# Attention pairs that run on over the borders of batches, and a final normalisation in chunks of four tiles

**Profile.** The page is one execution under the profiler, slowest core; times in us unless marked ns, Lnnn a source line. Parts: engine busy times, 40 slices in busy tenths (PEclk is TensorE's granted clock), DMA queues, the critical chain, the costliest instruction groups (busy, mean ns, idle before and its releaser), DMA issues.

```text
span 3932.8 us, 94590 instructions
## 1 busy us (share of the span) xinstructions
PE 3525.5 (90%) x23736; PEld 2935.7 (75%) x23736; DVE 2578.9 (66%) x9370; ACT 2737.2 (70%) x6685; POOL 1801.7 (46%) x2086
## 2 busy tenths in 40 slices
PE   7999999999999699999889998998999898999994
PEld 5787877878778587777777777777777777777773
DVE  4555555656556577777777777777777777777773
ACT  5565655756556587777778777777777777777772
POOL 0000000000000376676667666676667666766671
PEclk9999999999999799999999999999999999999997
DMA  2010000100000100000000000000000000000000
GB/s 102 27 40 30 34 34 27 40 28 38 30 31 36 49 3 2 3 10 24 7 4 7 26 8 4 7 26 7 4 3 12 23 4 3 8 26 7 4 4 14
DMA packets 62423, 78.53 MB, mean 20 GB/s; under 512 B 30135, under 2 KB 42037, under 8 KB 60981
## 3 DMA queue, kind: packets, MB, share of 16 engines
q1 hardware_dynamic: 62004, 74.13, 5.5%
HBM read 24.85 MB, written 1.05 MB: 7 GB/s over the span
## 4 chain that ended last, share of the span: by engine, by line
PE 64%; DVE 11%; issue 11%; ACT 9%; POOL 3%; ACTq 1%; DMA 1%; DVEq 0%; SPq 0%; POOLq 0%; PEldq 0%; PEld 0%
PE bank L1273 8%; PE bank L1257 7%; PE bank L1343 7%; PE bank L1326 6%; PE bank L410 6%; PE bank L1187 4%; PE bank L1264 4%; PE bank L1189 4%; PE bank L1188 4%; PE bank L1334 4%; PE bank L1318 3%; PE bank L402 3%; DVE turns L1067 3%; ACT qk_raw L857 2%; DVE ssum L1072 2%
## 5 line engine op out<-in xcount | busy, mean ns | idle before, releaser
L465 ACT ACTIVATE p_e<-s_m,row_min 128x128 f32<-128x128 f32 (+2 forms) x2560 | 953.2, 424 | 40.9 <-issue 19.9
L426 DVE CUSTOM_DVE_ANT_0 s_m<-bank,mask_l,q_neg 128x128 f32<-128x128 f32 (+1 forms) x1536 | 500.3, 363 | 343.1 <-PE bank L1326 329.5
L474 ACT ACTIVATE p_t<-bank 128x256 f32<-128x256 f32 (+2 forms) x1024 | 464.1, 453 | 316.9 <-PE bank L1264 252.8
L694 POOL TENSOR_TENSOR rinv<-sfl,neg_half 128x8 f32<-128x8 f32 x384 | 684.3, 1782 | 0.0
L426 DVE CUSTOM_DVE_ANT_0 s_m<-bank,mask_w,sink_g 128x128 f32<-128x128 f32 (+1 forms) x1024 | 388.2, 415 | 441.5 <-PE bank L1257 437.6
L1343 PE MATMUL bank<-v_both,p_t 128*128 128x65 f32 x4608 | 616.3, 270 | 68.1 <-DVE o_n L451 68.0
L1343 PEld LDWEIGHTS bank<-v_both,p_t 128*128 128x128 f32 x4608 | 581.6, 193 | 91.1 <-issue 87.6
L495 POOL TENSOR_TENSOR row_sink<-row_min,rows_b 128x4 f32<-128x4 f32 x256 | 51.0, 199 | 1161.3 <-DVE row_min L426 1161.3
L1326 PE MATMUL bank<-f_arena 128*128 128x256 f32 (+1 forms) x1536 | 513.9, 417 | 43.4 <-ACT f_arena L878 32.3
L692 POOL TENSOR_TENSOR r_s<-turns 128x512 f32<-128x512 f32 x384 | 528.2, 1376 | 30.7
L1063 DVE TENSOR_TENSOR turns<-qk_raw,cos_s 128x512 f32<-128x512 f32 x384 | 302.3, 787 | 272.5 <-ACT qk_raw L857 270.9
(11 more groups left out here) (148 smaller groups left out, 7137.6 us busy)
## 6 DMA issues: line engine op xcount, KB each, us to landing
w_stage<-wr_arena SPq DMA_DIRECT2D x40, 384.0 KB, 2.6
raw<-in_wqkv SPq DMA_DIRECT2D x7, 1536.0 KB, 6.0
w_stage<-wr_arena SPq DMA_DIRECT2D x40, 256.0 KB, 2.3
w_stage<-wg_arena SPq DMA_DIRECT2D x24, 384.0 KB, 2.6
w_stage<-wg_arena SPq DMA_DIRECT2D x24, 256.0 KB, 2.3
wo_l<-in_wo_l SPq DMA_DIRECT2D x12, 256.0 KB, 2.8
f_in<-x_cur SPq DMA_DIRECT2D x24, 128.0 KB
f_in<-x_cur SPq DMA_DIRECT2D x24, 127.0 KB
```

The lines of the kernel that those rows point to most:

```text
L426: nc.vector.tensor_tensor_reduce(out=s_m[:, t, e * w:(e + 1) * w], in0=bank[B_S[t]][:, e * w:(e + 1) * w], in1=mask, scale=scale(t, head), ...
L465: last = nc.scalar.activation(p_e[:, t, o:o + w], s_m[:, t, e * w:(e + 1) * w], ACT.Exp, bias=row_min[:, c:c + 1], scale=-1.0)
L474: nc.scalar.activation(p_t[:, t, 0:2 * (pad + w)].rearrange("p (e n) -> p e n", e=2)[:, :, 0:w], bank[B_T[t]][:, 0:2 * (pad + w)].rearrang ...
L694: nc.gpsimd.tensor_tensor(rinv[:, buf, :], sfl[:, buf, :], neg_half[:, 0:HC], ALU.pow).then_inc(lp_inv.sem, 1)
```

**Old kernel.**

| what | value |
|---|---|
| median of 3 runs | 3943.82 us (3936.27 to 3948.56) |
| the profiled execution's own time | 3934.61 us |
| its span in the profile | 3932.8 us |
| TensorE matmul / weight load busy | 3525.5 us (90%) / 2935.7 us (75%) |
| VectorE, ScalarE, GpSimd busy | 2578.9 us (66%), 2737.2 us (70%), 1801.7 us (46%) |
| mean granted clock of TensorE | 0.967 |
| chain that ended last, by engine | PE 64%, DVE 11%, issue 11%, ACT 9%, POOL 3% |
| first attention, from its first x transpose to the meeting of the engines | 25.97 to about 1320.3 us |
| the same copy of x (ScalarE, line 795), first and eighth batch | 26.7 and 1162.0 us |
| last VectorE sum of the last feed-forward, start | 3900.18 us |

**Task.**

```python
def attn(x, Wq, bq, Wk, bk, Wv, bv, Wo, bo, sinks):      # H = 64, HK = 8, HD = 64, WINDOW = 128
    q = (x @ Wq.T + bq).reshape(B, S, H, HD).transpose(0, 2, 1, 3)
    k = jnp.repeat(heads(x @ Wk.T + bk), H // HK, axis=1)
    v = jnp.repeat(heads(x @ Wv.T + bv), H // HK, axis=1)
    scores = jnp.where(allowed, q @ k.T * HD ** -0.5, -1e30)
    probs = softmax(concat([scores, sink], -1))[..., :-1]
    return merge(probs @ v) @ Wo.T + bo

def ffn(x, ...):
    for i in range(6):
        x = attn_layer(shift_tokens(x), Wqkv[i], q_scale[i], k_scale[i], Wo[i]) + x
        x = ffn_layer(shift_tokens(x), ln_g[i], ln_b[i], W1[i], b1[i], W2[i], b2[i]) + x
    return x

x = layernorm(x + attn(x, ...))
x = layernorm(x + ffn(x, ...))
```

**Modification.** Four things. The batches are unrolled by two, and the groups are of kinds: "first" and "last" (fill and drain of the pipeline, now once for all batches), "head" (first group of a later batch), "turn" (last group of a batch but the last) and "mid". In a "turn" group the next batch's x transposes lie at step 3, its K and Q projections at steps 4 to 6 and its V projections at steps 5 and 7, through bank 1; V has two buffers. In a "head" group the sum of the finished batch lies at step 3, its statistics at step 4 and its normalisation at step 6, and bank 7 is zeroed at step 4; GpSimd copies the result to `x_cur` in place of ScalarE. The key projections go through bank 1 in the groups that don't turn. The final normalisation is cut into four chunks of four tiles: chunks 0 to 2 are summed beside the last feed-forward, and chunk 3 follows it; there is one store a chunk, and the engines no longer meet before it.

In the diff "..." also stands for removed lines, which the kernel above shows.

```diff
         v_both = sb("v_both", [P, TT * max(KV, LH) * VW])
-        v_a = v_both[:, 0:TT * KV * VW].rearrange("p (t g d) -> p t g d", t=TT, g=KV)
+        v_a = v_both[:, 0:2 * TT * KV * VW].rearrange("p (z t g d) -> p z t g d", z=2, t=TT, g=KV)
...
+        A_TURN = ((0, 3, 0), (2, 4, 0), (4, 0, 1), (5, 1, 1), (6, 2, 1))
+        AX_AT, AV_AT = 3, (5, 7)
+        AZ_AT, AS_AT, AN_AT = 3, 4, 6
+        def all_batches(eng, batch):
+            batch(0, 0, True, False)
+            with eng.Fori(0, NB // 2 - 1) as n:
+                batch(n * 2 + 1, 1, False, False)
+                batch(n * 2 + 2, 0, False, False)
+            batch(NB - 1, 1, False, True)
+        def all_groups(eng, first, last, body):
+            body(0, 0, "first" if first else "head")
+            with eng.Fori(0, KV // 2 - 1) as j:
+                body(j * 2 + 1, 1, "mid")
+                body(j * 2 + 2, 0, "mid")
+            body(KV - 1, 1, "last" if last else "turn")
+        def a_side(i, kind):
+            return [(n, ahead) for step, n, ahead in (A_TURN if kind == "turn" else A_SIDE)
+                    if step == i and not (ahead and kind == "last")]
+        def key_bank(kind, ahead):
+            return B_P if kind == "turn" and ahead else B_R
...
                     nc.scalar.activation(o_t[:, p % 2, :], o_turned, ACT.Copy).then_inc(a.o_sb.sem, 1)
...
+        def sinks_pool(pool, it, pairs, sink_of):
...
-            end_phase(sp, 2)
             o_v = out.rearrange("b (t p) d -> p (b t) d", p=P)
-            with sp.Fori(0, NB) as b:
-                sp.wait_ge(n_out.sem, n_out.after(b, 1))
-                sp.dma_start(o_v[:, bass.ds(b * TT, TT), :], x_cur[:, bass.ds(b * TT, TT), :]).then_inc(out_done.sem, 16)
-            sp.wait_ge(out_done.sem, 16 * NB)
+            for c in range(FC):
+                sp.wait_ge(n_out.sem, n_out.after(c, 1))
+                sp.dma_start(o_v[:, c * FT:(c + 1) * FT, :], x_cur[:, c * FT:(c + 1) * FT, :]).then_inc(out_done.sem, 16)
+            sp.wait_ge(out_done.sem, 16 * FC)
...
             pool.wait_ge(ld_x.sem, 16)
...
+            def keep_x(b):
                 pool.wait_ge(xt_ps.sem, xt_ps.after(b, 0))
                 settle(pool)
...
+                nc.gpsimd.tensor_copy(x_in[:, :, :], x_cur[:, bass.ds(b * TT, TT), :]).then_inc(xin_ready.sem, 1)
+            def keep_rows_a(b):
+                pool.wait_ge(z_done.sem, z_done.after(b, 0))
+                settle(pool)
+                nc.gpsimd.tensor_tensor(x_bo[:, :].rearrange("p (t d) -> p t d", d=DM), x_cur[:, bass.ds(b * TT, TT), :],
+                                        bo_b[:, :].unsqueeze(1).broadcast_to([P, TT, DM]), ALU.add).then_inc(xbo_ready.sem, 1)
+            def replace_x(b):
+                pool.wait_ge(ln_done.sem, ln_done.after(b, 2))
+                settle(pool)
+                nc.gpsimd.tensor_copy(x_cur[:, bass.ds(b * TT, TT), :], x_mid[:, bass.ds(b * TT, TT), :]).then_inc(cur_done.sem, 1)
+            def sink_pair(g):
+                return lambda p: sink_b[:, bass.ds(g * GH + 2 * p, 2)].unsqueeze(1).broadcast_to([P, 2, 2])
+            def batch(b, par, first, last):
+                it = b * KV
+                if not last:
+                    keep_x(b + 1)
+                sinks_pool(pool, it, range(3), sink_pair(0))
+                if not first:
+                    pool_rstd(pool, TT, var_done, b - 1, mom_done)
+                    keep_rows_a(b)
+                sinks_pool(pool, it, range(3, GP), sink_pair(0))
+                if not first:
+                    replace_x(b - 1)
+                with pool.Fori(1, KV) as g:
+                    sinks_pool(pool, it + g, range(GP), sink_pair(g))
+            keep_x(0)
+            keep_rows_a(0)
+            all_batches(pool, batch)
+            pool_rstd(pool, TT, var_done, NB - 1, mom_done)
+            replace_x(NB - 1)
             end_phase(pool, 1)
             nc.gpsimd.memset(v_l[:, :, :, HD:VW], 1.0).then_inc(zeros.sem, 1)
...
             lo_part(L * FC - 1)
...
+            for c in range(FC):
+                tiles = slice(c * FT, (c + 1) * FT)
+                pool_rstd(pool, FT, n_var, c, n_mom, n_moments[:, tiles, :], n_rstd[:, 0, tiles], n_rstd[:, 1, tiles])
         @block.scalar
...
             act.wait_ge(ld_small.sem, N_SMALL)
...
+            def keep_xt(b):
                 act.wait_ge(xt_ps.sem, xt_ps.after(b, 1))
...
+                act.wait_ge(proj_ready.sem, proj_ready.after(b * KV, 0))
+                nc.scalar.activation(xt_hi[:, 0:S], bank[B_R][:, 0:S], ACT.Copy).then_inc(xt_hi_done.sem, 1)
+            def project(n, it, g, odd, b):
+                act.wait_ge(proj_ready.sem, proj_ready.after(it, n + 1))
+                if n == 0:
+                    for e in range(2):
+                        r = slice(HD * e, HD * e + HD)
+                        last = nc.scalar.activation(k_c[r, odd, e, :], bank[b][r, 0:S], ACT.Identity,
+                                                    bias=bk_c[r, bass.ds(g, 1)])
+                else:
+                    p = n - 1
+                    act.wait_ge(A.scores.sem, A.scores.after(it, 2 * p - 2))
+                    last = nc.scalar.activation(q_c[:, p % 2, :], bank[B_P][:, 0:S], ACT.Identity,
+                                                bias=bq_c[:, bass.ds(g * GP + p, 1)])
+                last.then_inc(proj_done.sem, 1)
+            def batch(b, par, first, last):
+                def body(g, odd, kind):
                     it = b * KV + g
                     def side(i):
...
+                        for n, ahead in a_side(i, kind):
+                            project(n, it + ahead, (0 if kind == "turn" else g + 1) if ahead else g, (odd + ahead) % 2,
+                                    key_bank(kind, ahead))
+                        if kind == "turn" and i == AX_AT:
+                            keep_xt(b + 1)
+                    att_act(act, A, it, span(A, kind == "first", kind == "last"), ((0, P), (0, S)), side, nothing, True)
+                all_groups(act, first, last, body)
+            keep_xt(0)
+            for n in range(3):
+                project(n, 0, 0, 0, B_P)
+            all_batches(act, batch)
             end_phase(act, 1)
             def split_qkv(l, z):
                 act.wait_ge(la.sem, la.after(l, 32))
...
             dve.wait_ge(const_ready.sem, 14)
...
+            def keep_xt(b):
                 dve.wait_ge(xt_hi_done.sem, xt_hi_done.after(b, 1))
...
+                nc.vector.tensor_tensor(xt_lo[:, 0:S], bank[B_R][:, 0:S], xt_hi[:, 0:S].bitcast(F32),
                                         ALU.subtract).then_inc(xt_lo_done.sem, 1)
...
+            def keep_v(b, par, t):
+                dve.wait_ge(v_ps.sem, v_ps.after(b, t + 1))
+                nc.vector.tensor_tensor(v_a[:, par, t, :, 0:HD], bank[B_R][:, :].rearrange("p (g d) -> p g d", d=HD),
+                                        bv_b[:, :].rearrange("p (g d) -> p g d", d=HD), ALU.add).then_inc(v_done.sem, 1)
+            def set_sinks(part, it, g):
+                lo, hi = ((0, 2), (2, GH))[part]
+                dve.wait_ge(A.masked.sem, A.masked.after(it, -2 * GH + 4 if part == 0 else 0))
+                nc.vector.tensor_copy(sink_g[:, lo:hi], sink_n[:, bass.ds(g * GH + lo, hi - lo)]).then_inc(sink_set.sem, 1)
+                dve.wait_ge(sink_set.sem, sink_set.after(it, part + 1))
+            def residual_a(b):
+                dve.wait_ge(A.y.sem, A.y.after(b * KV + (KV - 1), GP))
+                dve.wait_ge(xbo_ready.sem, xbo_ready.after(b, 1))
                 nc.vector.tensor_tensor(z_b[:, :, :].rearrange("p t d -> p (t d)"), bank[B_Y][:, 0:S], x_bo[:, :],
                                         ALU.add).then_inc(z_done.sem, 1)
+            def statistics_a(b):
                 dve.wait_ge(z_done.sem, z_done.after(b, 1))
                 dve_stats(dve, TT, lambda t: z_b[:, t, :], st_done, mom_done, b)
+            def normed_a(b):
                 dve.wait_ge(var_done.sem, var_done.after(b, 3))
+                settle(dve)
                 for t in range(TT):
                     nc.vector.tensor_scalar(x_mid[:, bass.ds(b * TT + t, 1), :].rearrange("p t d -> p (t d)"), z_b[:, t, :],
                                             moments[:, t, 0:1], rstd[:, t:t + 1], ALU.subtract,
                                             ALU.mult).then_inc(ln_done.sem, 1)
+            def batch(b, par, first, last):
+                def body(g, odd, kind):
+                    it = b * KV + g
+                    def side(i):
+                        if i == 0:
+                            set_sinks(1, it, g)
+                        if i == 4 and kind != "last":
+                            set_sinks(0, it + 1, 0 if kind == "turn" else g + 1)
+                        if kind == "turn":
+                            if i == AX_AT:
+                                keep_xt(b + 1)
+                            if i in AV_AT:
```

(142 more changed lines are left out.)

130 lines of the change are left out of this document (19 added, 111 removed).

**After the run.** The kernel now needs 3.9% less time.

The changed kernel took 3792.15 us (median of 4 runs, 3780.80 to 3793.65) against 3943.02 us, ratio 0.961 with a 95% interval of 0.959 to 0.964: 151 us less. The forecast was 3815 us (3788 to 3845). The profiled execution took 3793.65 us.

A forecast was written before the change was run, and what follows sets the result against it. It took TensorE to set the first attention's pace and starve at batch borders: 3943.8 less 106 us for seven borders (19.8 - 4.7 = 15.1 each) and 22.5 us for the tail gave 3815 us, range 3788 to 3845.

The forecast's parts named there:

- The mechanism of the forecast: First attention's borders: TensorE starves at a lower clock during drain, normalisation and serial x, V, K, Q; change saves 106 us.
- the distance of score matmuls at 19.8 us: Last border of the first attention: three pairs took 33.0 us where 13.2 was due, so a border costs 19.8 us.
- the term that was off: Work laid between pairs at a border of the first attention: 4.7 us stays of 19.8, net 15.1 saved.
- TensorE's 2 us: Border: six V matmuls of 512 columns, two transposes and the zeroing between pairs, at most 3 us, estimated 2.
- VectorE's 2 us: Border: about half of VectorE's 2.60 + 1.46 us of work should delay a mask TensorE waits for, 2 us.
- the chain's 0.7: Border: the chain of transposes, ScalarE copy and VectorE subtraction adds perhaps 0.7 us.
- The tail: Final normalisation: 31.6 us shrink to one four-tile round of 8.3 plus 0.8 delay in the last feed-forward, 22.5 saved.
- The strongest way to slower: All 64 groups: key projection's new bank and longer pieces add waits, 2.9 us a group, 4001 us; slower had chance 0.03.

**Why the prediction was right, and where it was off.**

**The main cause of the 151 us is the border between batches of the first attention, where TensorE starved and then ran at a lower clock; it gave 125.6 us.** A border cost about 20 us: 162.2 us from batch to batch, where eight groups of pairs take 8 x 17.74 = 141.9 us. After the change it costs 1.4 us where the code runs straight on, and 144.6 - 141.9 = 2.7 us on average. In the traces the attention fell from 1294.5 to 1168.9 us (125.6 us), the last feed-forward with the final normalisation from 63.6 to 39.6 us (24.0 us), and the start by 1.3 us; together 150.9 us. The six layers between them took 9.9 us more, so the spans differ by 141.0 us; the medians differ by 150.9. That the first sum equals it is chance, as the two profiled executions lie 8.4 us under and 1.5 us above their medians. Of the 125.6 us, TensorE's idle time gave 56.8 and its busy time 68.8: about 47 us of that were the 240 warming matmuls (`keep_warm`) at the borders, which the change drops, and most of the rest is the same work at a higher clock.

The mechanism of the forecast held, its sizes less so: it was 22.9 us too high, and the measured median lies only 4 us above its lower bound of 3788. It charged too much to each border and did not see the jumps; both are below.

**What the border consisted of.** Three kernels between before and after divide the 125.6 us:

| what is done, on top of the line above | attention | less |
|---|---|---|
| kernel before | 1294.5 us | |
| batch loop written out by two, nothing else | 1271.9 us | 22.6 us |
| finished batch's normalisation laid into the next batch's first group | 1238.2 us | 33.7 us |
| next batch's x, K, Q and V laid between the pairs of the last group | 1195.1 us | 43.1 us |
| pipeline no longer drained and refilled (the change) | 1168.9 us | 26.2 us |

Each line is measured on top of the one above, one trace each, so another order could share the gain out differently; the attention left as it was took 1294.5 us in one trace and 1297.5 in another, so a line is good to about 3 us. The third line also has GpSimd copy the normalised batch and K in its new bank.

The prediction took the border for a drain, a normalisation and a serial chain, priced it by the distance of score matmuls at 19.8 us, and the average was 20.3. It did not see that nearly a fifth of the attention's gain (22.6 of 125.6 us) was the loop's jump back: at each jump ScalarE waited 2.2 to 2.4 us with no releaser before it took up the next batch's x, and TensorE's clock was still low behind it. The pipeline that runs on, after which the change is named, is worth 26 us; getting the serial work off the path is worth three times that.

**What stays at a border (the term that was off).** The prediction charged 4.7 us a border: 2 for TensorE's matmuls, 2 for VectorE's work delaying masks, 0.7 for the chain transposes, copy, subtraction. Measured at a border without a jump: 1.4 us, all of it TensorE's. With VectorE's share done twice, a turn group (a batch's last, with the next batch's x, K, Q and V) took 19.05 us for 19.02 and a head group (the next batch's first, with the normalisation) 17.85 for 17.85: there VectorE's work costs nothing; it is busy only 10.6 of the 17.74 us of a group without a border. With the six V matmuls done twice, each of the two pairs with V grew by 0.7 us: TensorE is full (17.61 of 17.74 us busy), so its own work counts in full. V adds 1.4 us, the x transposes 0.2 and the head group's share 0.1; 0.3 us of delay that a group without a border has is missing in the turn group. The term of 4.7 us should have been 1.4: TensorE's 2 us were somewhat too many, and VectorE's 2 us and the chain's 0.7 did not show at all. The stall, with a total cost of 2 and 4 us, at the two borders that still jump back makes it 2.7 on average. With that a border gained 162.2 - 144.6 = 17.6 us in place of 15.1, seven of them 123 us in place of 106, and the ends of the stage the 2 us that are left of the 125.6.

**The tail.** Forecast: 22.5 us saved, one round of four tiles left at 8.3 us and 0.8 us of delay by the sums slipped into the last feed-forward. Measured: 24.0 us, a last round of 7.9 us, a delay of 0.3 us; the rest is the gap of 0.6 us before the first round, where the engines met, which the forecast left out. With the new tail alone the kernel took 3915.16 us against 3944.85.

**The strongest way to slower** was that the key projection's new bank and the longer pieces add waits in all groups. They add next to none: a group without a border takes 17.74 or 17.75 us before and 17.74 to 17.80 after.

**The clock.** At the old border the granted clock was 0.55 and then 0.82; both stretches followed TensorE's idling. Now it stays at 1.00 at the borders without a jump; behind the second of the two jumps, where TensorE had stood 2.30 us, it was 0.59 for 4.2 us. The price of the clock is inside the lines of the table: in the kernel with only the normalisation moved, a V matmul took 0.63 us where TensorE had stood 3.75 us at a jump, and 0.39 where it had not.

**Why the early x copy alone gave nothing.** Taking x out from behind the normalisation on GpSimd alone left the attention at 1294.2 us, although TensorE's transposes came earlier. ScalarE's queue held the copy of the normalised batch, and then the jump back with 2.35 us of waiting, ahead of the next batch's x, and VectorE's held the normalisation itself. A chain that crosses four engines' queues is off the path only when it is moved in all of them, as the change does.

**What stays open.** The six layers' stage took 2548.7 to 2585.7 us over the kernels of this study with the same code. With the batch loop of the kernel before written out by two it was 37.0 us longer, 21.5 of them in the four steps with the layer loop's jump; with the changed kernel's batches written out in full 27.0, 20.5 of them there. The 9.9 us by which the changed kernel is longer than the kernel before lie elsewhere: its four waits at these jumps came to 0.9 us more, TensorE's busy time for the same matmuls to 8.2 us more. Why a jump costs 2.5 us in one program and 5.7 in another was not settled. The traces show one thing that goes with it: in the 8 us before TensorE goes on, there is one DMA packet of 16384 bytes of the kind "instruction" where it waited 2.3 to 2.7 us (the kernel before and the changed one), and there are two where it waited 3.4 to 4.0 us (the batches written out in full) or 5.6 to 5.7 us (the batch loop written out by two). Why these programs fetch two is open; that the place of the code matters is a guess. Moving code by a known amount was not tried.

**What to carry to other kernels.**

Price a border by the distance between the same instruction on either side of it, minus the steady distance; then charge the work laid into the pipeline to the engine that is full; here an engine that was busy 60% took 1.5 us more in a group without making it longer. Before crediting a gain to overlap, look whether written-out code has also removed a loop's jump, and compare stages, not totals: here 22.6 us won in one stage were lost in another that was not touched. Moving one engine's wait helps only if no other engine's queue holds the same order.

**What the runs showed of the hardware that was not expected.**

- A loop's jump back left TensorE idle with no releaser for 2.06 and 2.30 us in the full pipeline and 3.75 us at a drained border, ScalarE and VectorE for 1.4 to 2.6 us at the same place; with the lower clock after it (V matmuls of 0.63 us for 0.39), a drained border with a jump was 4.7 to 6.6 us longer than one without. The Trainium skill, page "Runtime: NRT & Kernel Launch", section "Instruction fetch mechanics", says that a taken branch to code outside the fetched window makes the sequencer fetch it before it goes on. The traces agree: with the waits of 2.06 to 3.75 us come DMA packets of the kind "instruction" (six, 0.07 MB, from 462 to 469 us in the changed kernel at its first jump), and at the border without a jump shown above (1043 to 1050 us) there are none. The kernel without a batch loop, whose batches took 143.3 to 144.0 us with no such wait, agrees too.
- The same section of the Trainium skill, "Instruction fetch mechanics" in "Runtime: NRT & Kernel Launch", says that kernels prefer to be written out in full where possible. Here the measurement decides otherwise: written out in full, the attention was 4.8 us shorter, and the kernel 24 us longer (3816.44 us, one run), as the later stage took 27.0 us more.
- The cost of a jump in unchanged code depends on the program around it: TensorE's four waits at the layer loop came to 9.7 us in the kernel before, 10.6 in the changed one, 14.8 in the changed one written out in full and 22.7 in the kernel before written out by two.
